# Routing by an inverse map: tiles gather their rows instead of having them sent

**Profile.** One profiled execution on the slowest core, in us unless ns is written; L12 is line 12 of the kernel. 1 busy time (PEld: TensorE's weight loads), 2 busy tenths in 40 slices (PEclk: granted clock), 3 DMA queues, 4 the chain that ended last, 5 costly groups with the idle time before them and its releaser, 6 DMA issues. The chain is left out here.

```text
span 2041.2 us, 28304 instructions
## 1 busy us (share of the span) xinstructions
PE 1565.5 (77%) x6076; PEld 920.1 (45%) x6077; DVE 1281.9 (63%) x2380; ACT 988.5 (48%) x1594; POOL 1187.3 (58%) x1147
## 2 busy tenths in 40 slices
PE   5677777777778738999883577877777778379996
PEld 2222222222248638999872222222222227346664
DVE  5799999999985201111113599999999996201112
ACT  4777777777752101222211677777777772111112
POOL 3699999999951440122222399999999991311110
PEclk8799999999986859999996699999999995589997
DMA  5877777887773122688664677777777774323333
GB/s 150 189 172 175 171 173 176 179 178 173 175 225 117 54 59 69 194 235 240 191 195 92 167 175 173 174 173 170 174 179 179 175 174 170 99 70 105 106 110 104
DMA packets 108959, 319.37 MB, mean 156 GB/s; under 512 B 19644, under 2 KB 76172, under 8 KB 98060
## 3 DMA queue, kind: packets, MB, share of 16 engines
q1 hardware_dynamic: 97080, 302.37, 58.5%
q0 software_dynamic: 11840, 16.54, 3.9%
HBM read 256.65 MB, written 62.18 MB: 156 GB/s over the span
## 5 line engine op out<-in xcount | busy, mean ns | idle before, releaser
L684 POOL TENSOR_TENSOR mamba_dbu<-mamba_rep 128x462 f32<-128x462 f32 x640 | 676.6, 1084 | 43.2 <-DMA mamba_rep<-dt_rows 38.3
L492 PE MATMUL mamba_ysum<-mamba_hc,all_sel 128*128 128x462 f32 x800 | 424.4, 614 | 235.1 <-DVE mamba_hc L786 234.1
L606 ACT ACTIVATE mamba_state<-mamba_rep,all_m_acol 128x462 f32<-128x462 f32 x640 | 388.8, 638 | 242.8 <-DVE mamba_last L801 241.8
L804 DVE TENSOR_TENSOR_SCAN mamba_state<-mamba_state,mamba_carry,mamba_dbu 128x462 f32<-128x462 f32 x400 | 454.6, 1173 | 7.1 <-ACT mamba_state L606 7.1
L492 PEld LDWEIGHTS mamba_ysum<-mamba_hc,all_sel 128*128 128x128 f32 x800 | 127.2, 194 | 517.8 <-DVE mamba_hc L786 500.8
L679 POOL TENSOR_TENSOR mamba_hcp<-mamba_last,mamba_rep 128x462 f32<-128x462 f32 x240 | 266.6, 1111 | 45.0 <-DVE mamba_last L801 37.3
L801 DVE TENSOR_TENSOR_SCAN mamba_last<-mamba_state,mamba_last,mamba_dbu 128x462 f32<-128x462 f32 x240 | 280.0, 1167 | 14.7 <-POOL mamba_dbu L684 7.7
L786 DVE TENSOR_TENSOR mamba_hc<-mamba_state,mamba_rep 128x462 f32<-128x462 f32 x400 | 248.3, 623 | 0.0
L487 PE MATMUL mamba_ysum<-mamba_hcp,all_sel 128*128 128x462 f32 x480 | 239.1, 581 | 0.0
L1140 POOL DMA_INDIRECT token_rows<-moe_eo,moe_dest x44 | 68.3, 1553 | 280.2 <-ACT moe_eo L1297 176.9
L1355 DVE TENSOR_TENSOR moe_h<-moe_sg,moe_up 128x512 f32<-128x512 f32 x62 | 42.6, 688 | 270.5 <-PE moe_up L1178 199.6
(11 more groups left out here) (209 smaller groups left out, 2208.8 us busy)
## 6 DMA issues: line engine op xcount, KB each, us to landing
mamba_rep<-bc_rows SPq DMA_DIRECT2D x168, 462.0 KB, 6.9
mamba_rep<-dt_rows SPq DMA_DIRECT2D x168, 462.0 KB, 7.4
weights_wgu<-in_L_gu_dram SPq DMA_DIRECT2D x88, 512.0 KB
dt_rows<-mamba_dd SPq DMA_DIRECT2D x168, 115.5 KB, 7.6
weights_w<-in_L_w_dram SPq DMA_DIRECT2D x16, 1024.0 KB, 8.4
slot_rows<-mamba_fill SPq DMA_DIRECT2D x24, 522.0 KB, 5.6
mamba_xs<-seq_scratch SPq DMA_DIRECT2D x92, 116.0 KB, 9.2
moe_xs<-slot_rows SPq DMA_DIRECT2D x44, 130.5 KB, 3.1
```

Source lines behind the costliest of these rows:

```text
L492: nc.tensor.matmul(ysum[:, 0:TC], sel[:, i // NM, :], hc[:, n % HCD, :], start=False, stop=end).then_inc(hc_summed, 1)
L606: nc.scalar.activation(state[:, STATE_BANK[i], 0:TC], rep[:, par * REP_ROWS + i // NM, :], ACT.Exp, scale=m["acol"][:, i:i + 1]).then_inc( ...
L684: pool.tensor_tensor(dbu[:, i % 4, :], rep[:, first + NG + i // NM, :], rep[:, first + 2 * NG + i % NM, :], ALU.mult).then_inc(dbu_ready, 1)
L804: nc.vector.tensor_tensor_scan(bank, bank, dbu[:, i % 4, :], carry[:, i:i + 1], ALU.mult, ALU.add).then_inc(scan_done, 1)
```

**Starting point.**

| what | before |
|---|---|
| time, median of 3 runs | 2055.07 us (2031.25 to 2055.98) |
| the profiled execution's own time | 2043.0 us |
| its span in the profile | 2041.2 us |
| granted TensorE clock, mean of the span | 0.901 |
| TensorE matmul busy | 1565.5 us (77%) |
| VectorE busy | 1281.9 us (63%) |
| ScalarE busy | 988.5 us (48%) |
| GpSimd busy | 1187.3 us (58%) |

**Computes.**

```python
x = x + _L0_conv_ref(_ln_c(x), ...)
t = _to_tokens(x)
t = t + _L0_ffn_ref(_ln_t(t), ...)
...
x = x + _L1_conv_ref(_ln_c(x), ...)
t = _to_tokens(x)
t = t + _L1_ffn_ref(_ln_t(t), ...)

def _L0_ffn_ref(x, router_w, w_gate, w_up, w_down, sg, su, sd):
    ...
    top_vals, top_idx = jax.lax.top_k(logits, TOP_K)          # TOP_K = 2, N_EXPERTS = 8
    top_w = jax.nn.softmax(top_vals, axis=-1)
    comb = jnp.sum(jax.nn.one_hot(top_idx, N_EXPERTS, dtype=xf.dtype) * top_w[..., None], axis=1)
    for e in range(N_EXPERTS):
        h = jax.nn.silu(xf @ w_gate[e]) * (xf @ w_up[e])
        out = out + comb[:, e:e + 1] * (h @ w_down[e])
    out = out + jax.nn.silu(xf @ sg) * (xf @ su) @ sd

def _L1_ffn_ref(x, router_w, w1, b1, w2, b2):
    ...                                                       # C = 432, chosen_e the best expert
    kept = pos < C                                            # pos: rank of the token in its expert
    buf = jnp.zeros((E, C, D), dtype=x.dtype).at[chosen_e, pos_c].add(x_flat * kept[:, None].astype(x.dtype))
    h = jax.nn.gelu(jnp.einsum('ecd,edf->ecf', buf, w1) + b1[:, None, :], approximate=False)
    eo = jnp.einsum('ecf,efd->ecd', h, w2) + b2[:, None, :]
    y = eo[chosen_e, pos_c] * (chosen_p * kept.astype(x.dtype))[:, None]
```

**Modification.** The normalised rows are stored in token order by ordinary DMAs. Routing builds, for every slot, the number of its token (and in layer 0 its share) by products of one-hot matrices on TensorE, which add up in PSUM. Every tile then gathers its rows from token order by an indirect DMA. Outputs of layer 0's routed tiles are added to two buffers in turn (token_rows0, token_rows1), the second one zeroed before; GpSimd adds the two ahead of the second scan. Layer 1 writes to a buffer of its own (last_rows). The filling of slots goes; ten shared tiles instead of four stand ahead of the loop over shared tiles.

```diff
@@ expert_tiles
+    def gpsimd_tile(pool, t):
+        if l == 0:
+            pool.wait_ge(fetched[t // GT], 16 * FROM)
+            pool.tensor_tensor(rows[:, t, :], rows[:, t, :], more[t // GT][:, t % GT, :], ALU.add).then_inc(summed, 1)
...
@@ phase_mamba
-            sp.wait_ge(filled, 2)
-            slots = g["xs"].rearrange("(n p r) c -> n p (r c)", p=P, r=4)
-            for n in range(slots.shape[0]):
-                sp.dma_start(slots[n], fill[:, :, :].rearrange("p r c -> p (r c)")).then_inc(rows_filled, 16)
-            sp.wait_ge(rows_filled, 16 * slots.shape[0])
+            if l == 0:
+                sp.wait_ge(rows_zeroed, 1)
+                zeros = hc[:, :, :].rearrange("p n c -> p (n c)")
...
+                    sp.dma_start(g["to"][1][own, :].rearrange("(p r) c -> p (r c)", p=P),
+                                 zeros[:, 0:B * HW // 2 // P * C]).then_inc(rows_stored, 16)
@@ phase_route1, VectorE (TensorE multiplies near_hot by far_hot into back, which adds up over the groups)
+            for k in range(GROUPS):
...
+                nc.vector.tensor_tensor(near_hot[:, k % 2, :, :], near[:, own].unsqueeze(2).broadcast_to([TT, GT, CT]),
+                                        lane[:, :].unsqueeze(1).broadcast_to([TT, GT, CT]), ALU.is_equal).then_inc(hot_steps, 1)
+                nc.vector.tensor_tensor(hot[:, :, :], far[:, own].unsqueeze(2).broadcast_to(wide),
+                                        bases[:, :].unsqueeze(1).broadcast_to(wide), ALU.is_equal).then_inc(hot_steps, 1)
+                dve.wait_ge(hot_steps, 3 * k + 2)
+                nc.vector.tensor_tensor(far_hot[:, k % 2, :, :], hot[:, :, :], ids[:, own].unsqueeze(2).broadcast_to(wide),
+                                        ALU.mult).then_inc(hot_steps, 1)
...
-def scatter(nc, pool, g, top, sent):
-
-    for t in range(NT):
-        for c in range(top):
-            pool.indirect_dma_start(out=g["xs"][:, :], out_offset=bass.IndirectOffsetOnAxis(ap=g["slot"][:, c, t:t + 1], axis=0),
-                                    in_=g["xnx"][:, t, :], in_offset=None).then_inc(sent, 16)
+def store_rows(sp, g, xn_ready, straight):
+
+    for k in range(NT // GT):
+        own = slice(JUNK + k * GT * TT, JUNK + (k + 1) * GT * TT)
+        sp.wait_ge(xn_ready, (k + 1) * GT)
+        sp.dma_start(g["xs"][own, :].rearrange("(n p) c -> p n c", p=TT), g["xn"][:, k * GT:(k + 1) * GT, :]).then_inc(straight, 16)
@@ phase_moe0, GpSimd
-            pool.wait_ge(eo_ready, START + INSIDE)
-            scatter(nc, pool, g, TOPK[0], sent)
+            def gather(r):
+                if r >= 2:
+                    pool.wait_ge(r_turned, START + r - 1)
+                pool.indirect_dma_start(out=xs[:, r % 2, :], out_offset=None, in_=g["xs"][:, :],
+                                        in_offset=bass.IndirectOffsetOnAxis(ap=row[:, r:r + 1], axis=0)).then_inc(x_loaded[r % 2], 16)
+
+            pool.wait_ge(rows_ready, 1)
+            pool.wait_ge(straight, 16 * GROUPS)
+            for r in range(3):
+                gather(r)
             for par in range(2):
                 pool.wait_ge(stored[par], 16 * HALF)
             for r in range(RTILES):
...
+                if r + 3 < RTILES:
+                    gather(r + 3)
+                pool.wait_ge(eo_ready, START + STILES + r + 1)
+                if r >= 2:
+                    pool.wait_ge(added[r % 2], 16 * (r // 2))
+                pool.indirect_dma_start(out=g["to"][r % 2][:, :], out_offset=bass.IndirectOffsetOnAxis(ap=row[:, r:r + 1], axis=0),
+                                        in_=eo[:, r % 2, :], in_offset=None, compute_op=ALU.add).then_inc(added[r % 2], 16)
@@ phase_moe0, TensorE
+            def invert(k):
+                pe.wait_ge(hot_ready, k + 1)
+                flat = far_hot[k % 2].rearrange("p n w k -> p n (w k)")
+                for i in range(PAIRS):
+                    mm = nc.tensor.matmul(back, near_hot[k % 2][:, i, :], flat[:, i, :], start=(k == 0 and i == 0),
+                                          stop=(k == GROUPS - 1 and i == PAIRS - 1), skip_group_check=True)
+                mm.then_inc(hot_used, 1)
...
-            with pe.Fori(2, HALF) as i:
+            for n in range(4, LOOSE):
+                widen_shared(tile(0, n))
+                narrow(tile(0, n - 1), shared=True)
+                if 5 <= n <= 8:
+                    invert(2 * (n - 5))
+                    invert(2 * (n - 5) + 1)
+            with pe.Fori(LOOSE // 2, HALF) as i:
@@ phase_experts1, GpSimd
-            scatter(nc, pool, g, TOPK[1], sent)
...
+            gather(0)
+            gather(1)
             for e in range(NE):
...
+                if e + 2 < NE:
+                    gather(e + 2)
                 for i in range(CTILES):
                     pool.wait_ge(eo_ready, START + CTILES * e + i + 1)
...
+                    pool.indirect_dma_start(out=g["last"][:, :], out_offset=rows(e, i, 1),
+                                            in_=eo[:, e % 2, i, :], in_offset=None).then_inc(stored[e % 2], 16)
```

More of the change, by code:

```diff
@@ L203, in x_tiles, with expert_tiles, group @@
             "act_copied": act_copied, "vec_steps": vec_steps}
-def expert_tiles(nc, a, g, ctx, l, rows):
+def expert_tiles(nc, a, g, ctx, l, rows, more=None):
     sb, ps, sem = memory(nc, ctx, f"combine{l}", g["used"])
     T, LOADS = g["T"], NT // GT
-    fetched, ready = [sem(f"fetched{k}") for k in range(LOADS)], sem("ready")
+    fetched, ready, summed = [sem(f"fetched{k}") for k in range(LOADS)], sem("ready"), sem("summed")
+    FROM = 2 if l == 0 else 1
+    src, lead = (g["to"], JUNK) if l == 0 else ([g["last"]], SPARE)
+    def group(tile, k):
+        return tile[:, k * GT:(k + 1) * GT, :]
     def sync(sp):
         for k in range(LOADS):
-            src = g["to"][k * GT * TT:(k + 1) * GT * TT, :].rearrange("(n p) c -> p n c", p=TT)
-            sp.dma_start(rows[:, k * GT:(k + 1) * GT, :], src).then_inc(fetched[k], 16)
+            own = slice(lead + k * GT * TT, lead + (k + 1) * GT * TT)
+            for i, dst in enumerate((group(rows, k), more[k] if more else None)[0:FROM]):
+                sp.dma_start(dst, src[i][own, :].rearrange("(n p) c -> p n c", p=TT)).then_inc(fetched[k], 16)
+    def gpsimd_tile(pool, t):
+        if l == 0:
+            pool.wait_ge(fetched[t // GT], 16 * FROM)
+            pool.tensor_tensor(rows[:, t, :], rows[:, t, :], more[t // GT][:, t % GT, :], ALU.add).then_inc(summed, 1)
     def room_free(sp):
@@ L283, in phase_mamba @@
         turn = state[:, 0:2, :]
-        tiles = x_tiles(nc, a, g, ctx, room, state[:, 2:5, :], ysum) if l == 0 else expert_tiles(
-            nc, a, g, ctx, 0, room[0:TT, 0:NT * C].rearrange("p (n c) -> p n c", n=NT))
+        if l == 0:
+            tiles = x_tiles(nc, a, g, ctx, room, state[:, 2:5, :], ysum)
+        else:
+            flat = [x[0:TT, :, :].rearrange("p n c -> p (n c)") for x in (hc, last, hcp, dbu)]
+            more = [flat[i][:, j * GT * C:(j + 1) * GT * C].rearrange("p (n c) -> p n c", n=GT)
+                    for i, j in ((0, 0), (0, 1), (0, 2), (1, 0), (1, 1), (1, 2), (2, 0), (3, 0))]
+            tiles = expert_tiles(nc, a, g, ctx, 0, room[0:TT, 0:NT * C].rearrange("p (n c) -> p n c", n=NT), more)
         ready = tiles["ready"]
@@ L865, in _ @@
             prefetch(sp)
+            sp.wait_ge(zeroed, 1)
+            for part in range(2):
+                own = slice(SPARE + part * B * HW // 2, SPARE + (part + 1) * B * HW // 2)
+                sp.dma_start(g["last"][own, :].rearrange("(p r) c -> p (r c)", p=P), zero[:, :]).then_inc(straight, 16)
+            store_rows(sp, g, xn_ready, straight)
+            sp.wait_ge(straight, 16 * (GROUPS + 2))
         @block.gpsimd
         def _(pool):
+            pool.memset(zero[:, :], 0.0).then_inc(zeroed, 1)
             pool.memset(before[:, :], 1.0).then_inc(consts, 1)
@@ L903, in _ @@
             pe.wait_ge(one_ready, 1)
-            pe.wait_ge(consts, 7)
+            pe.wait_ge(consts, 10)
             flat = one[:, :, :].rearrange("p e t -> p (e t)")
-            nc.tensor.matmul(rank_ps[:, 0:NE * NT], before[:, :], flat, start=True, stop=True).then_inc(counted, 1)
+            nc.tensor.matmul(rank_ps[0:TT, 0:NE * NT], before[:, :], flat, start=True, stop=True).then_inc(counted, 1)
             nc.tensor.matmul(tot_ps[:, 0:NE * NT], ones[:, :], flat, start=True, stop=True).then_inc(counted, 1)
+            for k in range(GROUPS):
+                pe.wait_ge(hot_ready, k + 1)
+                for i in range(GT):
+                    mm = nc.tensor.matmul(back, near_hot[:, k % 2, i, :], far_hot[:, k % 2, i, :], start=(k == 0 and i == 0),
+                                          stop=(k == GROUPS - 1 and i == GT - 1), skip_group_check=True)
+                mm.then_inc(hot_used, 1)
         @block.scalar
@@ new lines, in _ @@
+            then(nc.vector.tensor_scalar(far[:, :], far[:, :], ROUND, None, ALU.add))
```

(131 more changed lines are left out.)

217 lines of the change are left out of this document (113 added, 104 removed).

**Effect.** Faster: a run takes 3.9% less time than it did.

The changed kernel takes 1971.31 us (median of 10 runs, 1966.78 to 1974.98), the kernel before beside it 2054.9 us (median of 10, 2031.25 to 2063.74): a ratio of 0.961, with an interval of 0.958 to 0.964, so 83.6 us less by the medians. The two profiled executions have spans of 2041.2 and 1969.2 us, 72.0 us apart; what follows takes apart those 72.0 us.

The account below looks back on a forecast made before the run. TensorE was taken to bound the kernel except in two waiting stretches, one in each layer. The terms -43 + 12 - 5 - 14 + 3 = -47 gave 2006 us, range 1975 to 2040.

Parts of the forecast that it names:

- The stall in layer 0: Amid layer 0's shared tiles, a 43.3 us wait of VectorE for ScalarE's gate, taken to come from the sends: minus 43 us.
- the inverting products: Layer 0, between shared tiles: 48 products to invert the map, 96 matmul records at 0.13 us: plus 12 us.
- Layer 1: Layer 1: 24 sends (about 29 us) and a load (5) leave; one-hots (about 13) and four gathers (about 7) come: minus 14.
- Routed tiles and their adds: Layer 0's routed loop, TensorE already busy 222.59 of 240 us: gathers and two add chains give perhaps minus 5.
- The sum of the two buffers: Ahead of the next scan: adding the two buffers costs plus 3 us.
- Filling of slots: Under the scan's tail: filling lay hidden there, so its removal gives 0.
- The way out to the other side: Layer 0: remote wait stays, 44 gathers beside 44 adds delay each routed tile 1 us: about 2100 us; slower 0.07.

**Why the time fell by more than was forecast.**

**Main cause.** 48 indirect DMAs that GpSimd issued one behind the other, 1.22 us apart, held up the other engines in layer 0, although nothing in that time waited for their data: for 58.7 us TensorE crawled, with 42 matmul records, one in 2 to 3 us for much of it, and VectorE and ScalarE stood behind it or ran operations 15 us and more after their inputs were there. The change does away with this row of DMAs. Put back alone into the changed kernel, to rows that nobody reads, they cost 54.2 us (2025.5 against 1971.3 us); by as much the first routed tile starts sooner in the trace of the changed kernel (762.3 against 816.5 us). What in these DMAs slows the other engines stays open.

**The stall in layer 0: right cause, too small a size.** The forecast took the stall to come from the sends, "minus 43 us", and set 12 us for the inverting products against it: minus 31. It measured minus 54.2, and this is the step that failed: the size of the stall was taken from the longest single wait of one engine, VectorE, and not from what TensorE lost. TensorE crawled for 58.7 us, in which it did 42 records; at the 152 records in 20.00 us of a busy stretch these are 5.5 us of work, so 53.2 us were lost. Then came a wait of 7.3 us for the slots' rows ahead of the first routed tile, which also went with the sends and wasn't counted. The inverting products cost 11.4 us, as forecast (12). That accounts for 53.2 + 7.3 - 11.4 = 49 of the 54 us. Of the rest, some 5 us, an estimate gives 2.4 us to TensorE's clock behind the crawl (400 records there took 55.0 us at a mean granted clock of 0.94; at the rate of the busy stretch they take 52.6 us) and 0.8 us lie in the first scan; the last 2 us are not taken apart. How much an engine has lost is read better from its records per 20 us than from the longest line of the waits.

**Layer 1: minus 14 forecast, 16.2 us measured.** The forecast counted 24 sends and the load behind them (34 us) against one-hots and four gathers (20 us). The traces show 34.8 us from the first send to the first expert's rows before and 19.0 us from the first one-hot to them after; from the count of tokens it is 42.6 and 26.3 us.

**Routed tiles and their adds: minus 5 guessed, 11.6 us in the traces.** The loop over the 44 routed tiles itself gave only 1.6 us (254.6 to 253.0). The end of it gave 10.0 us: in the kernel before, each scaled output waited for the add before it, and from the last tile's transpose to the second scan's first load it took 32.2 us; with two targets for the adds it takes 22.2 us. The second target is not all of that: the changed kernel with a single one took 24.0 us there, and lost its time in the loop instead (272.5 us). The loop of the kernel before is not the same in every execution: in two runs in which only the sends stood later, in one of them with shared tiles written out ahead of the loop, the unchanged loop took 269.1 and 262.2 us. The medians are 83.6 us apart and the traces 72.0 us; that the 11.6 us between the two lie in this loop is likely, but not shown. The profiled execution of before was a quick one (2043.0 us, median 2054.9 us).

**The sum of the two buffers: plus 3 forecast, 8.9 us measured.** GpSimd takes 835 to 1054 ns (means by target) for each of 24 tiles of 96x256, and VectorE now waits for it (22.8 us in seven waits). With a single buffer, and so without the sum, the stretch from the second scan's first load to layer 1's count of tokens was 7.5 us shorter again (653.9 instead of 661.4 us). The second buffer pays all the same: with a single one the changed kernel took 1986.9 us instead of 1971.3 us, since gathers stand behind the adds in GpSimd's order and come late (loop 272.5 instead of 253.0 us). That the errors on the adds (6.6 us too little) and on the sum (5.9 us too little) nearly cancel is chance.

**Filling of slots: 0 forecast, and the end of the first scan shows none.** TensorE's last products of that scan began at 598.0 us before and 597.2 us after.

**The way out to the other side** that the forecast named, a stall that isn't the sends' doing, together with gathers that delay each tile, did not come: the stall is theirs, and the routed loop with gathers took 253.0 us.

In sum -54.2 - 16.2 - 11.6 + 8.9 + 1.1 = -72.0 us between the traces, against a forecast of -47 us: 25 us more, of which the stall makes 23.2. (2055 less 47 is 2008 us; the forecast's 2006 us is a slip.) With the stall at its measured size the sum would have given some 1985 us; that 1971.3 us lies below the range's lower end of 1975 us takes the 11.6 us between medians and traces as well, whose place is not shown.

**What to carry to other kernels.**

Where all engines slow down at once and wait for nothing in particular ("issue", "remote"), look at what GpSimd issues at that time: a long row of indirect DMAs one behind the other cost the others nearly its whole length here (53 of 59 us), whichever way the rows went, so turning sends into gathers gains nothing by itself; what gained was spreading them over the tiles that need them. Putting such a suspect back alone, to a place that nobody reads, prices it in one run. And once gathers and dependent adds share one queue, the wait of an add delays the gathers behind it: give the adds a second target, and price the summing of both.

**What the runs showed of the hardware.**

- **Indirect DMAs of 96 rows, one per 1.22 us, slow the issue of instructions on TensorE, ScalarE and VectorE.** This crawl begins some 9 us after the first one and ends some 9 us after the last (in the kernel before sends from 686.6 to 745.3 us, crawl from 695.4 to 754.1 us). Operations keep their length: VectorE's product took 0.69 us and ScalarE's copy 0.38 us in the crawl as outside it; the gaps between TensorE's matmuls grow to 2 or 3 us. Direction does not matter (put into the changed kernel, 48 sends cost 54.2 us and 48 gathers 55.6 us), nor does it matter whether the code runs in a loop or is written out. The 16 DMA engines were busy at only 0.28 to 0.31 in the mean and moved 80 to 90 GB/s meanwhile, so it is not their bandwidth as a whole that was used up.
- **Two per tile of about 5.8 us, or one per 2.5 to 2.9 us, do not.** In the routed tiles of the changed kernel TensorE did 138 to 153 records per 20 us; beside 24 spaced sends it did 127 to 152, and 91 in a first stretch in which it waited for VectorE. Twelve gathers 1.3 us apart in layer 1 showed no crawl either, but TensorE worked beside the last seven only, with matmuls of up to 0.72 us each, so that tells little.
- Every execution timed here was recorded as it ran (each has a granted clock on record). So no run tells whether the crawl would have its full length, or come at all, in an execution that isn't recorded.
- The Trainium skill, page "SBUF — State Buffer", section "SBUF: two separate sides", says that DMAs and compute operations use separate ports and can't slow each other. The traces agree for the operations themselves (0.69 and 0.38 us, as above) but not for the engines: TensorE's output fell from 152 to 7 records per 20 us. What path the crawling instructions share with the DMAs stays open.
- The Trainium skill, page "Runtime: NRT & Kernel Launch", section "Instruction fetch mechanics", has the sequencers fetch instructions in blocks by DMA queues of their own, so that new code would be what suffers. The trace speaks against that as the cause: during the crawl of the kernel before one instruction packet (0.01 MB) moved, and none from 754.1 to 816.3 us, where TensorE went on round the same loop at its full rate.
- **VectorE beside GpSimd:** a 96x264 multiply took 1226 ns instead of 429 ns in the mean, and a 96x768 compare 1410 ns instead of 954 ns, while GpSimd ran elementwise operations between its sends; single multiplies took 0.43 us or 2.0 us. The Trainium skill, page "SBUF — State Buffer", section "SBUF: two separate sides", describes a port pair that VectorE and GpSimd lock for a whole instruction; the run agrees in kind.
